# A message-passing kernel: two gathers fewer, a later wait for features, an earlier signal and an earlier table load

### Which function is being tuned?

```python
# x: (3125, 32); src, dst: (103125,), sorted by dst; edge_sh: (E, 4); edge_radial: (E, 8)
h = jnp.maximum(_layernorm(x, axis=-1), 0.0)

# layer 0
t = jax.nn.silu(edge_radial @ W1 + b1)
t = jax.nn.silu(t @ W2 + b2)
tpw = t @ W3 + b3                      # (E, 256): W00, W110, W01, W10, each 8 x 8 per edge
hs_e, hv_e = hs[src], hv[src]          # 8 scalars and 8 vectors of the source node
m0 = ALPHA * (einsum('eu,euw->ew', hs_e * sh0, W00) + INV_SQRT3 * einsum('eui,ei,euw->ew', hv_e, sh1, W110))
m1 = ALPHA * (einsum('eu,ei,euw->ewi', hs_e, sh1, W01) + einsum('eui,euw->ewi', hv_e * sh0, W10))
agg = segment_sum(concatenate([m0, m1]), dst) / sqrt(16)
x = x + (h_self + agg)

# layer 1
h = jnp.maximum(_layernorm(x, axis=-1), 0.0)
x = x + segment_sum(h[src], dst) / maximum(degree, 1)
```

### Which lines change?

Four edits. The last group's gather leaves out its last tiles that hold padding alone (two of them), and the waits for that group's features count two tiles fewer. In VectorE's step, the product of features and directions for the next group and its sum stand last, behind the next group's comparisons, the add of the aggregate and the sums of this group. The signal that layer 0 is done is given inside each branch instead of behind them. ScalarE takes a root of a scratch value right behind its branch.

```diff
+EMPTY = TILES - -(-E // P)
...
-        checks = sb("checks", [P, 8], F32)
+        checks = sb("checks", [P, 10], F32)
...
+        def landed(g, use):
+
+            filled = isinstance(g, int) and g == GROUPS - 1
+            return 16 * TG * use - (16 * EMPTY if filled else 0)
...
-            def gather(slot, use):
+            def gather(slot, use, tiles):
                 pool.wait_ge(idx_landed[slot], 16 * use)
                 pool.sem_inc(gathers_start, 1)
-                for t in range(TG):
+                for t in range(tiles):
...
-                gather(slot, use)
+                gather(slot, use, TG - EMPTY if last else TG)
...
             def copy_scalars(g, slot, use, first_step):
 
-                act.wait_ge(sources_landed[slot], 16 * TG * use)
+                act.wait_ge(sources_landed[slot], landed(g, use))
...
                 act.wait_ge(messages_stored, 16 * GROUPS)
+            nc.scalar.activation(checks[:, 9:10], checks[:, 7:8], ACT.Sqrt)
             for k, (b0, b1) in enumerate(HALVES):
                 act.wait_ge(x1_ready, k + 1)
...
             def vector_times_direction(g, slot, use, first_step):
 
-                dve.wait_ge(sources_landed[slot], 16 * TG * use)
+                dve.wait_ge(sources_landed[slot], landed(g, use))
...
                 products(g, slot, 1, first_step, others)
                 if not last:
-                    vector_times_direction(g + 1, (slot + 1) % 4, use + (slot == 3), False)
                     lanes_and_keys(g + 1, 0, False)
-                    dots(g + 1, slot + 1, first_step)
                 if not first_step:
                     add_aggregate(g - 1, before)
                 scalar_sums(g, 1)
                 vector_part(g, slot, 1)
+                if not last:
+                    vector_times_direction(g + 1, (slot + 1) % 4, use + (slot == 3), False)
+                    dots(g + 1, slot + 1, first_step)
...
                 dve.wait_ge(counts_written, 4 * GROUPS)
+                dve.sem_inc(layer0_done, 1)
             with dve.Else():
...
                 dve.wait_ge(aggregate_added, 1)
-            dve.sem_inc(layer0_done, 1)
+                dve.sem_inc(layer0_done, 1)
```

### Where does the old version spend its time?

How to read it: one execution, slowest core, us unless ns; L and a number is a source line. 1 busy time by engine, 2 the same in 40 slices (tenths; PEclk the granted TensorE clock), 3 DMA queues, 4 the chain that set the end, 5 groups by cost and what they waited for, 6 DMA issues and landing times.

```text
span 1127.4 us, 26824 instructions
## 1 busy us (share of the span) xinstructions
PE 903.3 (80%) x5791; PEld 429.9 (38%) x5791; DVE 983.2 (87%) x2538; ACT 738.4 (65%) x3059; POOL 813.5 (72%) x816
## 2 busy tenths in 40 slices
PE   2788888888888888888888888877787888878858
PEld 1333333334333433333333333333333333333338
DVE  7989898998889899888889898989889998989854
ACT  4266776676667676676667676777677667766730
POOL 5877777777777777777777777777777777777700
PEclk9879999999999999999999999999999999999978
DMA  4011111111111111111111111111111111111101
GB/s 90 9 18 20 18 19 17 19 18 19 17 18 19 19 17 19 19 19 18 17 19 19 18 17 19 19 19 17 18 19 19 17 19 19 18 17 19 15 4 19
DMA packets 69196, 21.78 MB, mean 19 GB/s; under 512 B 53838, under 2 KB 67168, under 8 KB 69168
## 3 DMA queue, kind: packets, MB, share of 16 engines
q0 software_dynamic: 25856, 13.29, 8.0%
q1 hardware_dynamic: 43312, 8.15, 4.0%
HBM read 20.56 MB, written 0.81 MB: 19 GB/s over the span
## 4 chain that ended last, share of the span: by engine, by line
POOL 55%; issue 28%; DMA 7%; DVE 5%; PE 4%; POOLq 1%; SPq 1%; DVEq 1%; ACT 0%; ACTq 0%
POOL h_src L367 55%; DMA h_src<-h_table,idx_sb 4%; DMA idx_sb<-src 2%; PE ps L553 2%; DVE stat L715 1%; DVE lhs L835 1%; DVE t L869 1%; SPq L292 1%; PE ps L474 1%; DVE hot L814 1%; DMA h_table<-counts 0%; DMA counts<-x 0%; PE ps L464 0%; PE ps L451 0%; POOLq L365 0%
## 5 line engine op out<-in xcount | busy, mean ns | idle before, releaser
L367 POOL DMA_INDIRECT h_src<-h_table,idx_sb x808 | 798.1, 988 | 257.5 <-issue 241.4
L474 PE MATMUL ps<-work,hot 128*40 128x280 f32 x1616 | 234.9, 410 | 89.7 <-DVE packed L902 89.0
L451 PE MATMUL ps<-w_sb,y 64*128 64x256 f32 x1616 | 220.1, 394 | 0.0
L621 ACT ACTIVATE hot<-iota_w,cur 128x40 f32<-128x40 f32 x808 | 200.0, 328 | 0.0
L849 DVE TENSOR_TENSOR work<-ps,lhs 128x768 f32<-128x768 f32 x202 | 192.5, 953 | 3.1 <-PE ps L451 2.9
L856 DVE TENSOR_TENSOR work<-ps,lhs 128x768 f32<-128x768 f32 x202 | 191.3, 947 | 0.0
L638 ACT ACTIVATE lhs<-h_src,sh_sb 128x32 f32<-128x32 f32 x808 | 181.9, 308 | 0.0
L590 ACT ACTIVATE y<-ps,b_sb 128x256 f32<-128x256 f32 x202 | 84.7, 470 | 146.8 <-PE ps L407 146.8
L451 PEld LDWEIGHTS ps<-w_sb,y 64*128 64x128 f32 x1616 | 163.0, 199 | 18.1
L474 PEld LDWEIGHTS ps<-work,hot 128*40 128x40 f32 x1616 | 91.6, 117 | 205.2 <-issue 162.4
L647 ACT CAST counts<-ps 128x275 f32 x404 | 161.0, 399 | 11.7 <-DVE counts L928 7.2
(11 more groups left out here) (111 smaller groups left out, 861.4 us busy)
## 6 DMA issues: line engine op xcount, KB each, us to landing
h_src<-h_table,idx_sb POOLq DMA_INDIRECT x808
packed<-rad SPq DMA_DIRECT2D x101, 32.0 KB, 1.7
idx_sb<-src SPq DMA_DIRECT2D x101, 4.0 KB
sh_sb<-sh SPq DMA_DIRECT2D x101, 16.0 KB
counts<-src SPq DMA_DIRECT2D x1, 404.0 KB, 3.2
counts<-dst SPq DMA_DIRECT2D x1, 404.0 KB, 3.8
counts<-first SPq DMA_DIRECT2D x1, 404.0 KB, 5.2
h_table<-counts SPq DMA_DIRECT2D x1, 400.0 KB, 4.3
```

Source lines behind the costliest of these rows:

```text
L367: nc.gpsimd.indirect_dma_start(h_src[:, slot, t, :], None, h_table, bass.IndirectOffsetOnAxis(ap=idx_sb[:, slot, t:t + 1], axis=0)).then_i ...
L451: m = nc.tensor.matmul(tpw_ps[:, half, t * NTP:(t + 1) * NTP], y2[q, slot % 2, edges:edges + P], w3_sb[q, :], start=False, stop=(k == 1))
L474: m = nc.tensor.matmul(agg_ps[t % 2 * UPPER:t % 2 * UPPER + WG, :], oh_w[:, t, :], terms[:, t, :], start=(t < 2), stop=(t >= TG - 2))
L621: m = nc.scalar.activation(oh_w[:, t, :], iota_w[:, :], ACT.Abs, scale=-1.0, bias=cur[:, slot % 4, t:t + 1])
```

### What were the times without the change?

| what | value |
|---|---|
| median of 3 runs | 1132.53 us (1130.98 to 1135.35) |
| the profiled execution, its own time | 1129.24 us |
| span in the profile | 1127.4 us |
| GpSimd busy | 813.5 us (72%), 808 gathers in it 798.1 us |
| VectorE busy | 983.2 us (87%) |
| TensorE busy | 903.3 us (80%) |
| ScalarE busy | 738.4 us (65%) |
| chain that ended last | GpSimd 55%, issue 28%, DMA 7%, VectorE 5%, TensorE 4% |
| VectorE's wait for gathered features | 26.6 us in 39 waits, the longest 2.2 us |

### What was predicted before the run?

GpSimd's 808 gathers of 988 ns were taken to pace the loop, so only the end gains: 3.5 + 1 + 0.9 = 5.4, some 6 us. Forecast 1126.5 us, 1120 to 1133 us in 8 of 10 cases.

### What happened to the run time?

The edit saved 1.3% of the run time.

The changed kernel takes 1116.05 us (median of 4 runs, 1115.83 to 1119.52) against 1131.76 us before (4 runs, 1127.2 to 1135.35). The ratio is 0.9871, with a 95% interval of 0.9829 to 0.9912: faster by 1.3%. The profiled execution took 1115.83 us, with a span of 1114.0 us, against 1129.24 us and 1127.4 us before.

What follows compares the result with a forecast made beforehand.

Steps and rivals of the forecast that it cites:

- should give nothing in the steady state: Loop: moving VectorE's wait for features to the end of its step gains nothing, since GpSimd sets the pace.
- a risk of 12 us on either side: Loop: VectorE's comparisons at another phase lengthen 806 gathers by 15 ns, 12 us, or opposite; slower overall had chance 0.10.
- The end of the kernel: Last group and what follows it: 3.5 + 1 + 0.9 = 5.4 us, with closing gaps some 6 us.
- The two gathers and the filled gap: Last group: landing 2.6 us earlier, reordered work filling VectorE's 2.20 us wait, shorter TensorE pause; about 3.5 us.
- The signal inside the branch: After the loop: of 2.79 us between last add and signal, 1 us gained, as TensorE leaves its own branch meanwhile.
- The table: Chain after the loop: table load of 1.28 us moved off it; variance ready only at 1096.20, so 0.9 us gained.

### Why was the prediction wrong?

The forecast was 1126.5 us, with a range down to 1120 us; measured were 1116.05 us. The direction was right, the size too small by more than half.

**The main cause of the outcome** is the loop. VectorE's new order made GpSimd's gathers shorter, 979 instead of 988 ns in the mean, and the gathers pace the loop. The time by which VectorE's operations on two SBUF operands hold up gathers (the stretch: what the gathers behind 45 us take beyond 0.942 us each) fell from 24.9 to 17.7 us in the profiled executions, 7.2 of the 13.4 us between them. With the new order alone the kernel took 1122.07 us against 1129.63 us, a ratio of 0.9937 (0.9920 to 0.9955), or 7.1 us; with the other three edits and the old order it took 1127.15 us, a ratio of 0.9974, or 2.9 us less than before.

**The step that failed** is the sentence that moving the wait "should give nothing in the steady state". It took GpSimd for independent of VectorE, because GpSimd waits for no semaphore. That GpSimd sets the pace was right: its pause between two gathers is 0.30 or 0.31 us in every trace, and with VectorE's long comparison (of key numbers) cut to a quarter, VectorE did 92 us less and waited 85 us for features, and the kernel took 1127.01 us in its one run. But the gathers' own length isn't constant. A gather that is held up by a comparison, product or sum of two SBUF operands ends 0.79 to 0.83 us behind that operation's end; before, 168 gathers behind 45 us were long, and nearly all of them ended so. The prediction saw the gap between the usual 0.94 us and the mean of 988 ns, and filed it as a risk of 12 us on either side; 12 us in the good direction would have ended at about 1114.5 us, outside its own range. The rows could have told what was at stake: 46 ns over the usual length on 808 gathers are some 37 us, of which 25 us are the stretch before. What part of it a new order would take off, they didn't tell.

How the order did it is told by the traces. VectorE's product of features and directions started, before, mostly in the first 0.2 us or the last 0.3 us of a gather's period of 1.25 us, that is, around a gather's start. The long comparison behind it mostly started 0.4 to 0.8 us behind a gather's start, and with its 0.78 us ran on over the start of the next: it held up 65 gathers for 6.3 us. After, 93 of some 98 products started 0.8 to 0.9 us behind a gather's start, and 94 of these comparisons 0.4 to 0.5 us, ending about as the next gather started: they held up 2, for 0.2 us. The sum of two product parts held up more gathers than before (90 instead of 35), but for 5.6 instead of 3.7 us. That this phase is better by design isn't shown: with VectorE's short and long comparison swapped the hold-ups moved to other operations (a stretch of 18.9 us, 1121.37 us), and with the new order and two gathers fewer one execution had 24.4 us of stretch.

**The end of the kernel** was forecast at 6 us. Without the stretch the profiled executions differ by 6.2 us (1104.3 and 1098.1 us). That the two agree is luck in part, since one term was too small, one was worth nothing, and 0.6 us came from what the forecast didn't have, the second layer's 625 matmuls, which took 22.1 instead of 22.7 us. Nor do the edits at the end give it by themselves: with the old order they gave 2.9 us. Term by term:

- The two gathers and the filled gap were put at 3.5 us. The two gathers alone shorten the train by 2.5 us, and from the end of the last gather to the last add it is 14.9 instead of 17.3 us: 4.8 us together. The term was too small: it left out that the landing itself would come sooner behind the last gather, 1.58 us after against 2.77 us before. The dropped tiles read node 0 over and over; in the new order with their sources spread instead, and all gathers kept, the landing came 1.40 us behind the last gather, against 3.12 us without the spread, and from the end of the last gather to the last add it was 15.0 instead of 16.7 us.
- The signal inside the branch was put at 1 us. From the last add to the first transpose it is 3.20 us before and 3.14 us after, and 3.26 to 3.54 us in the kernels of the experiments, wherever the signal stands. It gives nothing that can be measured. After, the signal is given at the start of this pause, TensorE begins 2.86 us behind it, and the profile puts TensorE's 3.28 us of idle time down to its own issue and no longer to the signal. So TensorE wasn't ready any sooner; that it spends this time leaving its own branch is likely, but not shown.
- The table was put at 0.9 us. From the variance's start to the root it is 1.09 us before and 0.21 us after: 0.88 us, as forecast.

**What stays open** is the size of the gain. New order and two gathers fewer together took 1120.93 us, ratio 0.9922 (0.9898 to 0.9945); the whole change, which adds only the 0.88 us of the table and a signal worth nothing, has 0.9871 (0.9829 to 0.9912). The intervals overlap. In the profiled executions the first had 24.4 us of stretch and the second 17.7 us, and the traces tell the difference: in 14 steps of the first (a step is VectorE's work on one group of eight tiles), TensorE's granted clock fell to 0.50 (1.2 GHz) where VectorE then waited 0.21 to 0.44 us for the matmuls, and its later operations held up the eight gathers around by 0.73 us instead of 0.14 us; in the second the clock fell 22 times, but where VectorE didn't wait. Why the clock fell at these points isn't shown. The parts also don't add up to the whole: by the medians the order alone gives 7.6 us, the three others alone 2.5 us, and all four 13.6 us against the same 19 runs of the kernel before (15.7 us against the four beside it). With the old order VectorE came to the last features 4.28 us behind the last gather without waiting, so that the earlier landing was worth nothing there; that this is the whole reason isn't shown.

### What carries over to other kernels?

A queue that waits for no semaphore can still be held up by another engine: compare the mean of its instructions with their usual length, and look at what the other engines run when a long one starts. Where GpSimd's gathers pace a loop, the operations of VectorE that read two operands from SBUF, and large copies within SBUF, are part of the gathers' cost, and taking work from VectorE or moving it may shift the hold-ups rather than end them. Padding that is gathered costs its issue and, where all of it reads one row, a late landing as well.

### What did the hardware show that I had not expected?

- A gather that starts while VectorE runs an operation on two SBUF operands and is held up ends 0.79 to 0.83 us behind that operation's end, in all eight traces with few exceptions. Operations with a PSUM operand, reductions, small copies and the additions into the counts (two SBUF operands, but only 128x25, 0.26 us) held up none before; a copy of 128x7240 within SBUF held one up to 4.48 us.
- Gathers of 128 times the same row land 1.2 to 1.7 us later than others: 2.76 to 3.12 us behind the last gather in the three traces in which ScalarE waited for them, 1.40 to 1.62 us in the three without such tiles in which it waited. The last packet came 2.46 to 2.79 us behind the last gather in the former three, 1.05 to 1.32 us in all five others. In the loop the landing came 1.5 us behind a group's last gather (median of 84 groups before).
- The way out of the branch took both engines some 3 us. VectorE's first instruction behind the branch came 3.10 us behind its last one inside before and 3.11 us after, and TensorE began 2.86 us behind the signal when that was given inside the branch. So giving the signal sooner gained nothing.
- A lower TensorE clock can reach the gathers of an engine that never waits for TensorE: the clock fell to 0.50, VectorE waited 0.21 to 0.44 us for the slower matmuls, and its later operations then fell on the gathers' starts (0.73 instead of 0.14 us of stretch in eight gathers).
